# Perceiver layer: weight panels of cross-attention's output projection staged in rooms shared with attention, loaded in its last units, panel 0 split first

## What was changed

The two stages (`wt_stage`) of the weight panels are now placed before cross-attention begins and stay there. During the keys and values, and during attention, their memory also serves as `kv_key` and `kv_val`, then `at_v_raw` (stage 0), and as `kv_whi`, then `at_kt1` (stage 1), which had rooms of their own. In the last pair of heads SyncE issues the load of x after the transpose of the sixth unit, the load of panel 0 after that of the seventh, and panel 1 after that of the eighth; before, x was issued after the eighth and the panels in the next block. In the projection ScalarE and VectorE split panel 0 ahead of the eight pieces of the turned rows (`high_first=1, low_first=1`), and panel 1 behind them as before. `root` is cut out of `Turner.scalar` and is called just ahead of it.

```diff
@@ -101,8 +101,8 @@
     with chip.nc.Block() as block:
         @block.sync
         def _(sp):
-            for n in range(2):
-                panels.load(sp, n)
+            while panels.next_load < 2:
+                panels.load(sp, panels.next_load)
             for dst, src in pairs:
                 sp.dma_start(dst, src).then_inc(chip.rows_loaded, 16)
             for dst, src, loaded in apart:
@@ -182,10 +182,12 @@
     def blocks(self, n):
         return self.bank(n)[:].rearrange("p (k n) -> p k n", n=P)
-    def scalar(self, act):
+    def root(self, act):
         if self.normed is not None:
             act.wait_ge(self.var_ready, self.norms + 1)
             self.nc.scalar.activation(self.small[:, 1, :], self.small[:, 0, :], ACT.Sqrt).then_inc(self.root_ready, 1)
+
+    def scalar(self, act):
         for n, (t, h) in enumerate(self.units):
             act.wait_ge(self.turned, self.first + n + 1)
             self.nc.scalar.activation(self.xt_hi[self.part(t, h)], self.blocks(n), ACT.Copy,
@@ -225,17 +227,22 @@
     def __init__(self, chip, ctx, tag, sources, to=None, stage=None):
-        self.nc, self.sources = chip.nc, sources
+        self.nc, self.sources, self.tag = chip.nc, sources, tag
         self.loaded = [chip.sem(f"{tag}_loaded{j}") for j in range(2)]
         self.hi_ready, self.lo_ready = chip.sem(f"{tag}_hi"), chip.sem(f"{tag}_lo")
         self.summed, self.taken = chip.sem(f"{tag}_summed"), chip.sem(f"{tag}_taken")
         self.stage = stage or [chip.sb(ctx, f"{tag}_stage{j}", [P, KD, HALF], F32)[:] for j in range(2)]
-        to = to or {}
-        self.in_ring = [n not in to for n in range(len(sources))]
+        self.to = to or {}
+        self.in_ring = [n not in self.to for n in range(len(sources))]
+        if ctx is not None:
+            self.place(chip, ctx)
+        self.next_load = 0
+
+    def place(self, chip, ctx):
+        to, sources, tag = self.to, self.sources, self.tag
         ring = {j: [chip.sb(ctx, f"{tag}_ring{q}{j}", [P, KD, HALF], F16) for q in range(2)]
                 for j in sorted({n % 2 for n in range(len(sources)) if self.in_ring[n]})}
         self.parts = [to[n] if n in to else [r[:] for r in ring[n % 2]] for n in range(len(sources))]
-        self.next_load = 0
     def load(self, sp, n):
         assert n == self.next_load
@@ -259,7 +266,7 @@
                                             op1=ALU.subtract).then_inc(self.lo_ready, 1)
-def project(chip, tag, panels, first, count, split_first, split_after, rows, addend, out, added=None, beside=None,
+def project(chip, tag, panels, first, count, split_first, split_after, rows, addend, out, added=None, beside=None, high_first=0, low_first=0,
             stats=None, ahead=None):
@@ -287,8 +294,11 @@
         @block.scalar
         def _(act):
+            turner.root(act)
+            for m in splits[:high_first]:
+                panels.high(act, m)
             turner.scalar(act)
-            for m in splits:
+            for m in splits[high_first:]:
                 panels.high(act, m)
                 if ahead is not None and m == 1:
                     for s in range(2):
@@ -300,8 +310,10 @@
         @block.vector
         def _(dve):
+            for m in split_first[:low_first]:
+                panels.low(dve, m)
             turner.vector(dve)
-            for m in split_first:
+            for m in split_first[low_first:]:
                 panels.low(dve, m)
             dve.wait_ge(chip.rows_loaded, 16 * chip.loads)
             if added is not None:
@@ -905,16 +917,10 @@
 class HeadLoads:
-    def __init__(self, chip, kt_d, v_d, room):
+    def __init__(self, chip, kt_d, v_d, room, room1, values_room):
         self.kt_d, self.v_d = kt_d, v_d
-        self.kt, self.v_raw = [room], None
+        self.kt, self.v_raw = [room, room1], values_room
         self.kt_loaded, self.v_loaded = [chip.sem(f"at_kt_loaded{j}") for j in range(2)], chip.sem("at_v_loaded")
-
-    def place(self, chip, ctx):
-        self.kt.append(chip.sb(ctx, "at_kt1", [P, NKV], F16)[:])
-
-    def room_for_values(self, chip, ctx):
-        self.v_raw = chip.sb(ctx, "at_v_raw", [P, KVT, HD], F32)[:]
     def rest(self, sp, tiles):
@@ -986,10 +992,8 @@
         part_sum = [chip.sb(ctx, f"at_psum{j}", [P, T, 2], F32) for j in range(2)]
         total = [chip.sb(ctx, f"at_total{j}", [P, T], F32) for j in range(2)]
         inv = [chip.sb(ctx, f"at_inv{j}", [P, T], F32) for j in range(2)]
-        heads.place(chip, ctx)
         sc = [chip.sb(ctx, f"at_sc{j}", [P, NKV], F32) for j in range(2)]
         prob = [[sc[j][:].bitcast(U16)[:, at:at + EC] for at in (0, NKV)] for j in range(2)]
-        heads.room_for_values(chip, ctx)
         probt = [chip.sb(ctx, f"at_probt{k}", [P, GB, P], F16) for k in range(4)]
         probt_dma = [chip.sb(ctx, f"at_probt_dma{j}", [P, EC // P, P], F16) for j in range(2)]
         kt, v_raw, kt_loaded, v_loaded = heads.kt, heads.v_raw, heads.kt_loaded, heads.v_loaded
@@ -1034,6 +1038,12 @@
                     if n == T + 1 and not last:
                         sp.wait_ge(v_quantised, 2 * i + 2)
                         heads.values(sp, 2 * i + 2)
+                    if n == SLOTS - 3 and last:
+                        sp.wait_ge(filled, CH * T * (HEADS - 1))
+                        sp.dma_start(x[:], x_d).then_inc(chip.rows_loaded, 16)
+                    if n == SLOTS - 2 and last:
+                        sp.wait_ge(v_quantised, HEADS)
+                        panels.load(sp, 0)
             sp.wait_ge(*stores[1])
             heads.values(sp, 0)
@@ -1041,8 +1051,8 @@
             heads.keys(sp, 1, 1, (1, 3, 2, 0))
             each_pair(sp, body)
-            sp.wait_ge(filled, CH * T * (HEADS - 1))
-            sp.dma_start(x[:], x_d).then_inc(chip.rows_loaded, 16)
+            sp.wait_ge(filled, CH * T * HEADS)
+            panels.load(sp, 1)
             for j in range(2):
                 sp.wait_ge(dma_turned[j], DMA0 + 16 * (HEADS * T // 2))
             sp.wait_ge(v_loaded, 16 * HEADS)
@@ -1972,6 +1982,10 @@
         x = chip.sb(whole, "x", [P, T, D], F32)
         x_loaded = chip.sem("x_loaded")
         start(chip, a["ident"], ident32, ident16, x_d, x, x_loaded)
+        wt_stage = [chip.sb(whole, f"wt_stage{j}", [P, KD, HALF], F32)[:] for j in range(2)]
+        flat = [stage.rearrange("p k n -> p (k n)") for stage in wt_stage]
+        panels2 = WeightPanels(chip, None, "wt", [h for w in ("wp", "wq2", "wk2", "wv2", "wo") for h in halves(a[w])],
+                               stage=wt_stage)
         with ExitStack() as cross:
             q_t = chip.sb(cross, "q_t", [P, HEADS, T * P], F16)
             exp_scale = chip.sb(cross, "exp_scale", [P, HEADS, T], F32)
@@ -1979,14 +1993,15 @@
             twice = chip.sb(cross, "q_twice", [P, T, HEADS, 2, HD], F16)
             vmax = v_scale[:, 1, :]
             col = chip.sb(cross, "vs_col", [P, 2, KD], F32)
-            heads = HeadLoads(chip, kt_d, v_d, x[:].rearrange("p t n -> p (t n)").bitcast(F16))
+            heads = HeadLoads(chip, kt_d, v_d, x[:].rearrange("p t n -> p (t n)").bitcast(F16), flat[1].bitcast(F16),
+                              flat[0].rearrange("p (k d) -> p k d", d=HD))
             with ExitStack() as c:
-                w_hi = chip.sb(c, "kv_whi", [P, 2, KD, HALF], F16)
+                w_hi = flat[1].bitcast(F16).rearrange("p (c k n) -> p c k n", c=2, n=HALF)
                 w_lo = chip.sb(c, "kv_wlo", [P, 2, KD, HALF], F16)
                 wk = chip.sb(c, "kv_wk", [P, 7, 2, KD // 2, HALF], F16)
                 kv_bias = chip.sb(c, "kv_bias", [P, 2 * D], F32)
-                key = chip.sb(c, "kv_key", [P, 2, D], F32)
-                val = chip.sb(c, "kv_val", [P, HEADS, 2, HD], F32)
+                key = flat[0][:, 0:2 * D].rearrange("p (s n) -> p s n", n=D)
+                val = flat[0][:, 2 * D:4 * D].rearrange("p (h s d) -> p h s d", s=2, d=HD)
                 tokens = ContextRows(chip, c)
                 kw = KeyWeights(chip, wk, x, key, a["wkv"])
                 q = o
@@ -2008,13 +2023,14 @@
                 queries = Queries(chip, c, q, exp_scale, twice)
                 stores = keys_and_values(chip, a["ctx"], tokens, kw, w_hi, w_lo, kv_bias, key, val, kt_d, v_d, v_scale,
                                          ident16, queries, q_t, heads)
-            attend_quantised(chip, q_t, exp_scale, heads, v_scale, col, twice, o, ident32, ident16, x_d, x, stores)
+            attend_quantised(chip, q_t, exp_scale, heads, v_scale, col, twice, o, ident32, ident16, x_d, x, stores, panels2)
         stats = row_stats_of(chip, whole)
         with ExitStack() as c:
             bias = chip.sb(c, "bias", [P, 4, D], F32)
             tables = chip.sb(c, "rope_tables", [P, 2, HD], F32)
             mask = chip.sb(c, "mask", [P, P], F32)
-            panels = WeightPanels(chip, c, "wt", [h for w in ("wp", "wq2", "wk2", "wv2", "wo") for h in halves(a[w])])
+            panels = panels2
```

(5 more changed lines are left out.)

## What the kernel has to compute

```python
x = x + xattn(layernorm(x), ctx, Wq, bq, Wkv, bkv, Wp, bp)     # x: 4 x 128 x 1024, ctx: 4 x 2048 x 1024
x = x + attn(layernorm(x), Wq, bq, Wk, bk, Wv, bv, Wo, bo)     # causal, rotary embedding
x = x + ffn(layernorm(x), gate_up_packed, gate_up_scales, down_packed, down_scales)   # 4-bit weights

def xattn(x, cond, Wq, bq, Wkv, bkv, Wp, bp):                  # 16 heads of 64
    q = (x @ Wq + bq).reshape(1, B * N, H, hd)                 # 512 queries
    kv = (cond @ Wkv + bkv).reshape(1, -1, 2, H, hd)           # 8192 keys and values
    k, v = kv[:, :, 0], kv[:, :, 1]
    q, k, v = fq_sym(q / 8), fq_sym(k), fq_sym(v, axis=tokens) # rounded to 127 levels
    p = fq_unsigned(softmax(q @ k.T))                          # rounded to 255 levels
    return (p @ v).reshape(B, N, C) @ Wp + bp
```

## The kernel as it stood

| what | value |
|---|---|
| time, median of 3 runs | 2779.63 us (2777.3 to 2780.09) |
| profiled execution, its own time | 2777.66 us |
| its span | 2775.9 us |
| TensorE matmul busy | 2525.2 us (91%) |
| VectorE busy | 2084.2 us (75%) |
| ScalarE busy | 1142.4 us (41%) |
| GpSimd busy | 879.4 us (32%) |

### One profiled run, no edit

How to read it: one execution, slowest core, us unless ns; L and a number is a source line. 1 busy time by engine, 2 the same in 40 slices (tenths; PEclk the granted TensorE clock), 3 DMA queues, 4 the chain that set the end, 5 groups by cost and what they waited for, 6 DMA issues and landing times. The chain is left out here.

```text
span 2775.9 us, 42997 instructions
## 1 busy us (share of the span) xinstructions
PE 2525.2 (91%) x16296; PEld 1284.6 (46%) x16296; DVE 2084.2 (75%) x2967; ACT 1142.4 (41%) x1096; POOL 879.4 (32%) x385
## 2 busy tenths in 40 slices
PE   6699999999999999999878888888877999999998
PEld 3244444444444444444345454545554448544443
DVE  6877877778777877778679999999966434666664
ACT  3222222222222222222379999999982124311100
POOL 0432232223322233222256556466431460101100
PEclk9899999999999999999889999999998995899999
DMA  6043344433454345433668888888863223000000
GB/s 251 15 118 103 89 113 128 114 99 90 121 128 106 93 104 128 121 102 90 164 168 184 199 202 197 208 191 202 208 156 142 91 79 60 1 16 16 1 4 31
DMA packets 557343, 321.54 MB, mean 116 GB/s; under 512 B 401968, under 2 KB 533296, under 8 KB 552368
## 3 DMA queue, kind: packets, MB, share of 16 engines
q1 hardware_dynamic: 557232, 319.91, 44.7%
HBM read 149.95 MB, written 69.21 MB: 79 GB/s over the span
## 5 line engine op out<-in xcount | busy, mean ns | idle before, releaser
L1230 DVE TENSOR_SCALAR_CACHE_REDUCE at_sc<-at_score 128x1024 f32<-128x1024 f32 x512 | 601.6, 1219 | 21.0 <-PE at_score L1109 14.6
L1328 ACT ACTIVATE at_sc<-at_sc,at_bias,at_qs 128x4096 uint16<-128x4096 f32 x128 | 485.0, 3793 | 1.1 <-DVE at_bias L1242 1.1
L631 PE MATMUL kv_vacc<-kv_whi,kv_xthi 128*128 128x512 f16 x1024 | 388.9, 380 | 17.7 <-PEq L272 17.7
L631 PE MATMUL kv_vacc<-kv_wlo,kv_xthi 128*128 128x512 f16 x1024 | 388.9, 380 | 0.0
L631 PE MATMUL kv_vacc<-kv_whi,kv_xtlo 128*128 128x512 f16 x1024 | 388.9, 380 | 0.0
L639 PE MATMUL kv_kacc<-kv_wk,q_t 128*128 128x512 f16 x1536 | 347.0, 379 | 0.0
L712 ACT ACTIVATE q_t<-q_t 128x512 f16<-128x512 f32 x128 | 77.1, 626 | 503.1 <-POOL q_t L886 311.6
L884 POOL TENSOR_TENSOR q_t<-kv_rows 128x512 f32<-128x512 f32 x32 | 41.1, 1283 | 636.2 <-DMA kv_rows<-in_ctx 606.6
L639 PE MATMUL kv_kacc<-kv_wk,kv_xthi 128*128 128x512 f16 x768 | 229.5, 381 | 11.3 <-DVE kv_xtlo L490 11.3
L809 DVE SCALAR_TENSOR_TENSOR kv_val<-kv_vacc,kv_bias 128x512 f32<-128x512 f32 x128 | 87.7, 686 | 196.9 <-PE kv_vacc L631 193.1
L639 PEld LDWEIGHTS kv_kacc<-kv_wk,q_t 128*128 128x128 f16 x1536 | 150.3, 98 | 181.2
(11 more groups left out here) (228 smaller groups left out, 4329.3 us busy)
## 6 DMA issues: line engine op xcount, KB each, us to landing
kv_rows<-in_ctx SPq DMA_DIRECT2D x64, 512.0 KB, 7.0
values<-kv_val SPq DMA_DIRECT2D x32, 1024.0 KB, 6.4
keys_turned<-o SPq DMA_DIRECT2D x32, 1024.0 KB, 5.1
at_v_raw<-values SPq DMA_DIRECT2D x16, 2048.0 KB, 8.4
at_kt<-keys_turned SPq DMA_DIRECT2D x32, 512.0 KB, 5.2
x<-keys_turned SPq DMA_DIRECT2D x31, 512.0 KB, 5.2
x<-in_x SPq DMA_DIRECT2D x2, 2048.0 KB, 8.0
kv_wk<-in_wq SPq DMA_DIRECT2D x2, 2048.0 KB, 12.7
```

Source lines behind the costliest of these rows:

```text
L631: last = nc.tensor.matmul(v_acc[2 * s + c][:], a[s][:, k, :], b[:, c, k, :], start=(k == 0 and q == 0), stop=(k == KD - 1 and q == 2))
L1230: nc.vector.tensor_scalar(sc[n % 2][:, c * SC:(c + 1) * SC], score[pos % 2][:], 1.0, None, ALU.mult, ALU.max, accum_out=part_max[n % 2][:, ...
L1328: nc.scalar.activation(prob[n % 2][e], sc[n % 2][:, e * EC:(e + 1) * EC], ACT.Exp, bias=bias[n % 2][:], scale=qs_pair[j][:, t:t + 1], accu ...
```

## Forecast, written ahead of the run

A chain of loads, turns and splits, not one engine, was taken to bound the kernel here; 3.4 us earlier matmuls plus 1.4 of clock made 4.8, less up to 0.5 likely delay: 2775.0 us, range 2771.0 to 2779.5.

## Timing with the edit

Change in run time: -0.22%.

The changed kernel takes 2772.1 us (median of 12 runs, 2770.47 to 2773.31); the kernel before, run beside it, 2777.74 us (12 runs, 2776.65 to 2780.31). The ratio is 0.9978, 95% interval 0.9969 to 0.9987: 5.6 us faster. The profiled execution took 2772.54 us, its span is 2770.7 us.

The account below looks back on a forecast made before the run.

Parts of the forecast that it names:

- GpSimd's addition: In the projection: panel 0's low split begins before rows land near 2083, so the 8.83 us addition hits only panel 1's.
- The block of loads: Between attention's end and TensorE's turns: two load issues fewer on SyncE, saving 0.81 us.
- The start of the matmuls: In the projection: after high split, low split and four last turns, matmuls start near 2089.4, 3.4 us earlier.
- The clock: In the 22 us after the old matmul start: turns right ahead regain about 1.4 of 1.8 us lost.
- The loads in the last units: In attention's last units: the loads moved there delay by up to 1 us, likely none to 0.5.
- The side on which the time could have gone the other way: Before panel 0's low split: rows land before 2080.6, GpSimd goes first, kernel takes about 2783.5 us; slower given 0.06.
- The sum: Over the stretch from attention into the projection: 4.8 us gained; whole kernel 2775.0 us, 4.6 us under before.
- the forecast's two likely outcomes: For the whole kernel's time: within 0.2% of before, chance 0.57, or faster by over 0.2%, chance 0.37.

## Afterwards

### Why the prediction was right, and where its sizes were off

- **The cause.** The kernel is 5.6 us faster (interval 3.6 to 8.6 us) because the matmuls of cross-attention's output projection start 3.5 us earlier after attention (16.29 us after its end instead of 19.80) and run at full clock almost from the start (the fourth tile of their sums is taken from PSUM after 21.06 us instead of 22.71). The profile shows these 5.16 us in one place. Both halves of the change are needed. With the early loads alone, the same stretch became 3.1 us longer, because GpSimd's addition then held VectorE's low split of panel 0 back. With the new order of the splits alone it became 1.4 us shorter: panel 0 had not landed, so its high split began 8.1 us after attention's end instead of 4.1, and only the clock was won. Together they make it 5.2 us shorter.
- **The block of loads.** Two issues fewer were forecast to save 0.81 us. From attention's end to TensorE's first turn it was 5.05 us before and 4.11 after: 0.94. The forecast's own start of the high split, 2077.0 us, took off a little more than its 0.81 (2078.06 - 0.81 = 2077.25).
- **The start of the matmuls.** Forecast 3.4 us earlier from the chain high split (3.6), low split (4.4), four more turns; measured 3.5. The chain ran as forecast: 3.62, 4.43, then 4.1 us from the end of the low split to the first matmul. The forecast put it at 2089.4 us of the span and it stands at 2090.86, since attention itself ended 1.56 us later. Nothing points to the change for that: attention's first score matmul stands at 1362.7 us in the profile of before and at 1364.1 to 1364.9 in all five others, two of which have the old loads and the old memory.
- **The clock.** 1.4 us was forecast of the 1.8 us lost to the slow clock; 1.65 came back (22.71 - 21.06), so this term was sized too small. The lower level lasted 3.6 us into the matmuls before and 0.3 us in the changed kernel, and at half speed the difference costs half of its length, an estimate of 1.7 us. In all, the three kernels in which TensorE worked right ahead of the first matmul (the changed one, the one with the order alone, the old one with filler matmuls) took the fourth tile after 20.92 to 21.06 us, the three in which it had idled for 8.7 to 12 us after 22.71 to 23.06. With nothing but 28 filler matmuls put into the old kernel's gap, the stretch shortened by 1.8 us. The Trainium skill, "TensorE: Matmul & The Clock Gate", section "What's actually happening", says that the slow clock is the default and that activity lifts it; the granted clock over the 22 us of matmuls, 0.92 after the idling and 1.00 after the turns or fillers, agrees.
- **The loads in the last units.** Up to 1 us of delay was allowed for, 0 to 0.5 thought likely. The last transposes landed later (median 7.7 us instead of 6.7), and attention took 709.2 us instead of 709.1.
- **GpSimd's addition.** The forecast was that the low split of panel 0 would begin before the rows landed and so keep the addition off its path. It did, by 1.16 us (2082.31 against 2083.47), less than the 2.4 us forecast (2080.6 against 2083): the rows landed 8.9 us after attention's end, not 10. The order held with half the margin. GpSimd's addition then shows 11.98 us instead of 8.83: it waited out the rest of the low split. It was to hit panel 1's low split instead, which has slack, and hardly did: that one took 4.51 us, where it took 13.07 before. The side on which the time could have gone the other way is real. With the early loads and the old order the addition came first, the low split took 7.67 us instead of 4.43, and the kernel took 2781.9 us, 2.9 us more than before; with the addition held back in that same kernel the start of the matmuls came 3.3 us sooner. The Trainium skill, "SBUF — State Buffer", section "Who interferes with whom", says that a VectorE instruction with two SBUF inputs contends with a GpSimd instruction that reads SBUF, that the contention is an exclusive lock, and that the order of issue decides who blocks. These traces agree: each of the two was seen to wait, and VectorE's small subtractions, which read one input from PSUM, took 0.69 us beside the addition as without it.
- **The sum.** 4.8 us was forecast for the stretch, 5.16 measured; 2775.0 us was forecast for the kernel, 2772.1 measured; 1.9 of these 2.9 us are the kernel before itself, which took 2777.74 us in the longer series instead of 2779.63. The gain came out at 0.2%, on the border between the forecast's two likely outcomes (within 0.2%, and faster by more). That the time fell by about as much as the stretch rests on two differences of the profiles that cancel: attention ended 1.56 us later, and the part behind the fourth tile was 1.6 us shorter. Neither was forecast.
- **What stays open.** The time of the old kernel with filler matmuls fell by 4.2 us, 2.4 more than its stretch shows. In its profile, and in that of the changed kernel, the clock also rose sooner at three later places, ahead of self-attention's projections, of its output projection and of the feed-forward (together about 1.5 us). Whether that follows from the shifted times or is chance was not tried.

### What to carry to other kernels

When a load is moved forward, ask what else its landing releases: here the bias rows landed sooner too, and the GpSimd addition they release went ahead of the VectorE split on the critical path, so the early loads alone made the kernel slower. Put the long VectorE split ahead of the addition, by order or by a semaphore. Where a short step ahead of a run of matmuls can be late rather than early, place TensorE's small work right before the matmuls, since 9 us of idling cost 1.8 us of clock here.

### What the runs showed of the hardware that was not expected

- Two 2 MB loads issued 0.4 us apart do not share evenly: in the kernel before the first landed after 7.5 us, the second after 12.5 (12.1 with the new order of the splits and the old loads). A median of the two (10.0 us) is neither.
- A DMA transpose that is issued while a 2 MB load is under way keeps SyncE's queue for 5.55 to 6.27 us instead of 4.84.
- GpSimd's time in the profile includes its wait for VectorE: the same addition shows 8.84 us alone and 11.98 or 11.89 us where it started during a low split. VectorE's time does so too: a low split of 4.43 us shows 7.67 and 7.86 us where it started during the addition, and 13.07 us where it started just behind the addition (2092.7 after 2092.63).
